# Normed rows through DRAM and transposing DMAs, and a step that opens with the out projections

**Profile.** How to read it: one execution, slowest core, us unless ns; L and a number is a source line. 1 busy time by engine, 2 the same in 40 slices (tenths; PEclk the granted TensorE clock), 3 DMA queues, 4 the chain that set the end, 5 groups by cost and what they waited for, 6 DMA issues and landing times.

```text
span 2146.8 us, 56260 instructions; the slowest of 8 cores (2132.1 to 2146.8 us)
## 1 busy us (share of the span) xinstructions
PE 2076.8 (97%) x21462; PEld 1301.2 (61%) x21462; DVE 1122.5 (52%) x1943; ACT 1334.5 (62%) x1372; POOL 552.3 (26%) x685
## 2 busy tenths in 40 slices
PE   7999999999999979999999999999999999999998
PEld 4555666566665556656566566675665756656665
DVE  3465665666665345545455354553454535535554
ACT  2687888888887846565655756657566575573111
POOL 4222228888887210010100101101011010110110
PEclk9999999999999989999999999999999999999999
DMA  9447574444546632413223231240332313214221
GB/s 154 96 147 177 162 205 145 142 137 136 149 139 154 172 109 91 119 53 104 74 91 101 63 104 65 88 121 28 102 94 72 102 43 99 89 56 121 89 68 41
DMA packets 144662, 230.86 MB, mean 108 GB/s; under 512 B 77456, under 2 KB 96016, under 8 KB 143888
## 3 DMA queue, kind: packets, MB, share of 16 engines
q1 hardware_dynamic: 137584, 210.48, 32.8%
q0 software_dynamic: 6816, 16.78, 5.0%
HBM read 195.75 MB, written 39.86 MB: 110 GB/s over the span
## 4 chain that ended last, share of the span: by engine, by line
PE 87%; ACT 3%; DMA 3%; DVE 3%; issue 2%; POOL 1%; SPq 0%; DVEq 0%; ACTq 0%; POOLq 0%
PE mm L924 19%; PE mm L948 19%; PE sc L854 14%; PE pv L878 11%; PE mm L776 11%; PE mm L790 5%; PE mm L897 5%; ACT pb L1246 3%; DMA wr<-w_up 1%; ACT L1246 1%; PE mm L910 1%; DMA wdn_s<-wter 1%; DMA xT<-xt 1%; PE mm L805 1%; DMA wup<-wup_s 0%
## 5 line engine op out<-in xcount | busy, mean ns | idle before, releaser
L1246 ACT ACTIVATE pb<-sc,bias 128x1024 bf16<-128x1024 f32 (+1 forms) x1088 | 1145.8, 1087 | 342.0 <-PE sc L854 323.6
L948 PE MATMUL mm<-wdn,hT 128*128 128x512 fp8e4 x2048 | 482.9, 380 | 0.0
L924 PE MATMUL mm<-xnT,wup 128*128 128x256 bf16 x4096 | 460.3, 275 | 4.2 <-DMA wup<-wup_s 2.3
L924 PEld LDWEIGHTS mm<-xnT,wup 128*128 128x128 fp8e4 x4096 | 401.9, 99 | 56.2 <-issue 6.7
L878 PEld LDWEIGHTS pv<-vs,pb 128*128 128x128 bf16 x8376 | 348.4, 98 | 141.1 <-issue 29.8
L878 PE MATMUL pv<-vs,pb 128*128 128x65 bf16 x8376 | 382.4, 194 | 20.2 <-DVE pb L1065 12.2
L1257 ACT ACTIVATE hT<-mm 128x512 bf16<-128x512 f32 x256 | 152.7, 597 | 364.1 <-PE mm L924 363.9
L948 PEld LDWEIGHTS mm<-wdn,hT 128*128 128x128 bf16 x2048 | 182.2, 98 | 263.2 <-issue 76.7
L776 PE MATMUL mm<-xT,wq 128*128 128x512 bf16 x1024 | 307.8, 389 | 17.4 <-DMA xT<-xt 13.9
L854 PE MATMUL sc<-qt,kt 64*128 64x512 bf16 (+3 forms) x1152 | 209.8, 370 | 4.2 <-ACT pb L1246 4.0
L1325 POOL TENSOR_SCALAR wneg<-wr,thr 128x512 bf16<-128x512 f32 x128 | 211.1, 1658 | 4.4 <-DVE thr L1109 2.4
(11 more groups left out here) (72 smaller groups left out, 1295.0 us busy)
## 6 DMA issues: line engine op xcount, KB each, us to landing
wup<-wup_s SPq DMA_DIRECT2D x128, 512.0 KB, 4.3
wr<-w_up SPq DMA_DIRECT2D x64, 512.0 KB, 4.2
wr<-w_down SPq DMA_DIRECT2D x64, 512.0 KB, 4.1
yb<-x SPq DMA_DIRECT2D x32, 512.0 KB, 3.4
out<-yb SPq DMA_DIRECT2D x32, 512.0 KB, 2.6
xT<-xt POOLq DMA_DIRECT2D x16, 512.0 KB, 35.1
att_s<-ast SPq DMA_DIRECT2D x64, 128.0 KB, 2.6
wq<-w_qkv POOLq DMA_DIRECT2D x24, 256.0 KB, 7.0
```

Source lines behind the costliest of these rows:

```text
L924: ins = e.matmul(mm[k][:, 256 * b:256 * b + 256], wup8[:, (2 * g + b) % 16, ch, :], xnT[:, ch, :], start=(ch == 0), stop=(ch == 7))
L948: ins = e.matmul(mm[k][:], hT[:, fb, 128 * (i % 2):128 * (i % 2) + 128], wdn8[:, fb, 512 * h:512 * h + 512], start=(fb == 0), stop=(fb == ...
L1246: e.activation(pb[:, u % NPB, :, off:512], sc[u % 2][:, :, off:512], AF.Exp, bias=bias[:, col:col + 1], scale=0.125).then_inc(exp_done, 1)
```

**Starting point.**

| what | value |
| --- | --- |
| time, median of 3 executions | 2151.13 us (2147.51 to 2306.02) |
| the profiled execution: its time, and the span of its slowest core | 2148.53 us, 2146.8 us |
| TensorE busy with matmuls | 2076.8 us, 97% of the span |
| ScalarE, VectorE, GpSimd busy | 62%, 52%, 26% |
| granted TensorE clock, mean of the slowest core | 0.990 |
| share of TensorE in the chain that ended last | 87% |
| transposes of the normed rows, L910: share of that chain | 1% |
| idle time of TensorE before L910 | 1.9 us behind `xn`, 2.7 us of issue |
| store of 128 KB of attention output to DRAM, from issue to landing | 2.6 us median |
| transposing load `aT<-att_s` of 512 rows by 128 columns, from issue to landing | 3.3 us median |

**Computes.**

```
# per core: x (4096, 1024); 16 heads of 64, causal attention
q, k, v = split(x @ w_qkv)
att     = softmax(mask(q @ k.T / 8)) @ v
x1      = layernorm(x + att @ w_out)                     # "ln1"
xn      = x1 / (rms(x1) + 1e-8)
h       = gelu(xn @ ternary(w_up).T)                     # 1024 -> 4096, "up"
hn      = h / (rms(h) + 1e-8)
out     = layernorm(x1 + hn @ ternary(w_down).T)         # "down", "ln2"
```

**Modification.** The transposes on TensorE and the copies of VectorE are removed. After both row tiles of a step are normed, each `xn` tile is stored to DRAM (`xn_s`), and SyncE issues eight transposing DMAs of 256 rows by 128 columns from there into `xnT`, for which the up projection waits. The order in a step becomes: first out projection, `sums`, second out projection, then both down projections. In step 16 the first down projection, with the `sums` woven in, stays ahead of the out projections; in step 18 the `sums` come first, ahead of both down projections. The loads of the attention output are issued pair by pair as they are stored, not eight at once, from four buffers instead of two, and none of them inside step 15. In the first part, score blocks of pair 0 in chunks 0 to 4 are issued two at a time instead of one.

```diff
                     put("unpark", 2)
             if js[-1] == 4 * c + 2:
                 put("att_out", p, c)
-                outs[c] += 1
-                load_att()
-        outs, next_att, opened = [0] * NCH, [0, 0], [True]
-        def load_att():
-            c = next_att[0]
-            if (opened[0] and c < NCH and outs[c] == NP
-                    and next_att[1] == c):
-                put("load_att", c)
-                next_att[0] += 1
+                stored.append((p, c))
+                if c == NCH - 1 and p == 2:
+                    free[0] = 0
+                load_att(1)
+        stored, free, opened = deque(), [-1], [True]
+        def load_att(keep):
+            due = [x for x in list(stored)[:len(stored) - keep]
+                   if opened[0] and x[1] == free[0]]
+            for x in due:
+                stored.remove(x)
+                put("load_att", *x)
         def drain(lag, more):
             while pend and len(pend) > lag + more * (
...
                 for m in range(4):
                     load_q(m)
-        for n in range(0, len(first), BATCH):
-            batch = first[n:n + BATCH]
+        n = 0
+        while n < len(first):
+            size = 2 if first[n][0] == 0 and first[n][1] < 5 else BATCH
+            batch = first[n:n + size]
+            n += size
             for p, c, js in batch:
                 ready(p, c)
             wide = 0.0
...
             work.pull(rate * wide)
             if p > 0 or c >= 4:
                 side_pull(side_pace * wide)
-            drain(LAG, 3 - BATCH)
+            drain(LAG, 3 - size)
         work.finish()
         while pend:
             emit_pv()
+        load_att(0)
         def proj(i):
...
                 give("proj", i, h)
                 yield 4 * MM512
             if i % 4 == 3:
-                next_att[1] += 1
-                load_att()
+                free[0] += 1
+                load_att(0)
             put("ln1", i)
             def normed():
                 put("normed", i)
                 seen.add(("xn", i))
+                if i % 2 == 1:
+                    put("load_xn", i // 2)
             work.defer(6, normed)
-        def xn_trans(i):
-            while ("xn", i) not in seen:
+        def up(s):
+            while ("xn", 2 * s + 1) not in seen:
                 work.tick()
-            take("xn_trans", i)
-            put("xn_trans", i)
-            give("xn_trans", i)
-            yield 8 * MM128
-        def up(s):
-            opened[0] = False
             masks(len(self.units))
             for g in range(16):
                 take("up", s, g)
                 put("up", s, g)
                 give("up", s, g)
-                if g == 0:
+                if g == 1:
                     while pend:
                         emit_pv()
                 n = 8 * s + g // 2 + 4
                 if g % 2 == 1 and n < 128:
                     put("load_up", n, None)
             opened[0] = True
-            load_att()
+            load_att(0)
         def sums(s):
             take("sums", s)
...
         todo = deque(u for c, p in entries if c > 0
                      for u in self.att_units([p], c))
         filler = [0.0, 0.0] + [
-            32 * MM512 + 16 * MM128
+            32 * MM512
             + (s > 2) * (60 + 128 * MM512) for s in range(2, 16)]
         share = len(todo) / sum(filler)
         owed = 0.0
         for s in range(2, 19):
-            gens, late = [], []
             half = s - 2
             prev = s - 3
-            if 0 <= prev < 16:
+            gens = []
+            opened[0] = s != 15
+            down_first = s == 16
+            if 0 <= prev < 16 and down_first:
                 gens.append(woven(down(2 * prev), 3, sums(prev)))
             if 0 <= half < 16:
-                gens += [proj(2 * half), proj(2 * half + 1)]
-                trans = [xn_trans(2 * half), xn_trans(2 * half + 1)]
-            else:
-                trans = []
+                gens.append(proj(2 * half))
+            if 0 <= prev < 16 and not down_first:
+                gens.append(sums(prev))
+            if 0 <= half < 16:
+                gens.append(proj(2 * half + 1))
+            if 0 <= prev < 16 and not down_first:
+                gens.append(down(2 * prev))
             if 0 <= prev < 16:
-                gens.append(woven(down(2 * prev + 1), 5, *trans))
-            else:
-                late = trans
+                gens.append(down(2 * prev + 1))
             work.add(*gens)
             if s < 16:
                 owed += share * filler[s]
...
                     while pend:
                         work.pull(2 * MM512)
                         emit_pv()
-                work.add(*late)
             work.finish()
             if 0 <= half < 16:
                 up(half)
...
     vs = sb(ctx, "vs", [128, 4, NT, 130], BF16)
     pb = sb(ctx, "pb", [128, NPB, 2, 512], BF16)
     qs = sb(ctx, "qs", [128, NQS, 512], BF16)
-    ast = sb(ctx, "ast", [128, 2, 4, 128], BF16)
+    ast = sb(ctx, "ast", [128, 4, 4, 128], BF16)
     k0 = sb(ctx, "k0", [128, 1024], BF16)
...
                             stop=(ch == 7))
                     if half == 1:
                         ins.then_inc(filled[k], 1)
-                elif kind == "xn_trans":
-                    i = row[1]
-                    k, n = fill["xn_trans", i]
-                    w.wait_ge(emptied[k], n - 1)
-                    w.wait_ge(xn_done, i + 1)
-                    for ch in range(8):
-                        ins = e.transpose(mmb[k][:, 128 * ch:128 * ch + 128],
-                                          xn[:, i % 2, 128 * ch:128 * ch + 128],
-                                          idn[:])
-                    ins.then_inc(filled[k], 1)
                 elif kind == "up":
                     s, g = row[1:]
                     k, n = fill["up", s, g]
                     w.wait_ge(emptied[k], n - 1)
-                    for i in (2 * s, 2 * s + 1):
-                        ki, ni = fill["xn_trans", i]
-                        w.wait_ge(emptied[ki], ni)
+                    w.wait_ge(xn_in, 128 * (s + 1))
                     w.wait_ge(*turn(up_in, 8 * s + g // 2))
                     for b in range(2):
                         for ch in range(8):
...
                     ).then_inc(dve_link, 1)
                     w.wait_ge(dve_link, links)
                     a = n_att[p, c] - 1
-                    if a >= 2:
-                        w.wait_ge(*turn(ast_out, a - 2))
-                    dst = bass.AP(ast, 512 * (a % 2),
-                                  [[1024, 128], [64, 2], [128, 4], [1, 64]])
+                    if a >= 4:
+                        w.wait_ge(*turn(ast_out, a - 4))
+                    dst = bass.AP(ast, 512 * (a % 4),
+                                  [[2048, 128], [64, 2], [128, 4], [1, 64]])
                     e.tensor_tensor(
                         dst,
                         bass.AP(pv, 0, [[1024, 128], [512, 2], [66, 4],
...
                     s = st[:, i % 4]
                     w.wait_ge(ln1_done, i + 1)
                     if i >= 2:
-                        k, n = fill["xn_trans", i - 2]
-                        w.wait_ge(filled[k], n)
+                        w.wait_ge(*turn(xn_out, i - 2))
                         k, n = fill["sums", i // 2 - 1]
                         w.wait_ge(filled[k], n)
...
                     e.tensor_scalar(yb[:, i % 4], yb[:, i % 4], s[:, 12:13],
                                     s[:, 18:19], ALU.subtract, ALU.mult
                                     ).then_inc(x1_done, 1)
-                elif kind == "xn_trans":
-                    i = row[1]
-                    k, n = fill["xn_trans", i]
-                    w.wait_ge(filled[k], n)
-                    if i >= 2:
-                        ku, nu = fill["up", i // 2 - 1, 15]
-                        w.wait_ge(filled[ku], nu)
-                    e.tensor_copy(
-                        xnT[:, :, 128 * (i % 2):128 * (i % 2) + 128],
-                        mmb[k][:, 0:1024].rearrange("p (c n) -> p c n", n=128)
-                    ).then_inc(emptied[k], 1)
                 elif kind == "up":
                     s, g = row[1:]
                     k, n = fill["up", s, g]
...
                                 q_h[p - G1 + 1, :, 512 * c:512 * c + 512]
                                 ).then_inc(turn(qs_in, m)[0], 16)
                 elif kind == "load_att":
-                    c = row[1]
-                    for p in range(NP):
-                        w.wait_ge(*turn(ast_out, n_att[p, c] - 1))
+                    p, c = row[1:]
+                    w.wait_ge(*turn(ast_out, n_att[p, c] - 1))
                     if c > 0:
                         k, n = fill["proj", 4 * c - 1, 1]
                         w.wait_ge(filled[k], n)
                     else:
                         w.wait_ge(pv_done, att_end(2))
-                    for p in range(NP):
+                    e.dma_start(
```

(33 more changed lines are left out.)

**Forecast.** TensorE was taken to bound the kernel. Its terms, -14.4 + 11 + 7 + 2.6, gave +6 us, lowered to +2 us for shorter loads: 2153 us, no measurable change, between 2138 and 2170 us.

**Outcome.** Run time went up by 1.2%.

The changed kernel takes 2177.36 us (median of 4 executions, 2175.62 to 2179.17) against 2149.68 us for the kernel before in the same session: a ratio of 1.0122, with a 95% interval of 1.009 to 1.0154. It is 28 us slower, within the 2% that were called no change, and outside the stated range of 2138 to 2170 us. In some executions the cores of one die ran longer at a lower clock; all ratios here leave these out, the medians do not, and where no median is quoted the time is the ratio times the time of the kernel before.

The account below looks back on a forecast made before the run.

Parts of the forecast that it names:

- -14.4 + 11 + 7 + 2.6: TensorE's time in us: transposes removed, later up projections in steps 2 and 16, bare sums in step 18; together +6 us.
- the 4 us taken off the sum: Transposing loads of normed rows, shorter than the attention's, were to bring +6 us down to +2 us.
- the way of the normed rows: Out projections' end to normed row, store, eight issues, landing: 20 to 23 us, bare in step 2 (11 us) and 16 (7 us).
- the 14.4 us that the transposes would give: On TensorE, 32 removed groups of eight transposes, each holding the chain for 0.45 us, were to save 14.4 us.
- the 2.6 us of step 18: In step 18 TensorE waits 3 us from up projection to sums, no longer hidden by matmuls: about 2.6 us more than before.
- The way to the slower side: Sums waiting for VectorE, or loads queued behind stores on SyncE, cost every step 3 us or more: time near 2200 us.

**Why the prediction was wrong.**

The prediction was 2153 us, no measurable change; measured were 2177 us, 1.2% slower. The main cause is TensorE standing idle in three places, with no other work to fill the wait: 12.2 us ahead of the first out projection, for the load of the last block of attention output (9.2 to 12.2 us over the eight cores), and 15.8 and 6.6 us ahead of the up projections of steps 2 and 16, for the normed rows. With that load issued as soon as its block was stored, and with the rows of steps 2 and 16 alone transposed on TensorE again, the kernel took 2144.79 us, 0.9982 of the time before (0.9971 to 0.9992), while the other 14 steps kept the way through DRAM and the new order.

**The step that failed first: the sum "-14.4 + 11 + 7 + 2.6" has no term for the loads of the attention output.** The forecast let their new issue, pair by pair, pass without a price, though the diff holds the newest stored block back until another is stored. In the first chunk that next block comes only at the end of the first part: its store is issued at 768.71 us, the held load at 769.39 us, and TensorE starts at 778.32 us, 12.2 us idle. The kernel before had issued all eight loads between 736.14 and 746.82 us, under other work, as its timeline of SyncE shows:

```profile
736.14 10.68 SPq L1473 DMA_TRANSPOSE aT<-att_s  x8
```

With that one load issued at once and nothing else altered, the changed kernel went from 1.0122 to 1.0061 of the time before, about 13 us. It then took 2163.15 us, inside the 2138 to 2170 us that were forecast, so the term that the sum lacked was enough to carry the time out of them.

**Mis-sized: the 4 us taken off the sum.** The sum came to +6 us, and the forecast went by +2 because a load of half the rows should be shorter. Its issue was not: SyncE spent 1.21 us on a transposing issue of 256 rows and 1.18 us on one of 512 rows in the same kernel.

**Right: the way of the normed rows, and that nothing covers it in steps 2 and 16.** The forecast had 20 to 23 us from the end of the out projections to the up projection, and up projections 11 and 7 us later in these steps. On core 7 it was 20.1 us in step 2 (788.3 to 808.4), and the two steps grew by 12.6 and 7.6 us; the wait in step 16 was 6.6 us. With these two steps back on TensorE the ratio fell from 1.0122 to 1.0027, 20 us. The other steps hide the way behind two down projections, as was said: the view of the waits shows two for `xnT`, these. What the forecast left out in step 16 is the clock behind the wait. The up projection took 30.2 us there, against 27.96 us in step 17 at full clock (us, busy, granted clock, DMA share, GB/s):

```profile
2038.20:2068.40 30.20, 30.18 (x257) 0.93 0.49 153
```

The Trainium skill, "Advanced Engine Details and Errata", section "X-Bar Transpose (TRN2)", says that transposing DMAs are as fast as regular ones. The trace agrees for the landing: in the changed kernel a transposing load of 128 KB of attention output landed 2.7 us behind its issue, a plain load of 128 KB of queries 3.0 us (medians). It differs in the issue: SyncE spent 1.21 us on a transposing load of normed rows and 0.34 us on a plain store of them. Eight such issues were 10.3 of the 13.8 us from the last normed row to the up projection of step 2.

**Mis-sized: the 14.4 us that the transposes would give.** Steps 3 to 15 were to save 26 groups x 0.45 = 11.7 us and saved 7.7 on core 7 (1157.9 to 1150.2 us). TensorE's busy time fell by 13.0 us there (1135.9 to 1122.9), a little more than forecast; what the sum left out is new idle time. With the out projections and the sums at the head of the step, TensorE waits 0.61 us in each of these steps for VectorE to empty the bank of the first out projection, 7.9 us in all. The scores' idle time rose from 8.6 to 12.2 us, while that of the value matmuls fell from 10.5 to 6.2 us and that of the up projections from 2.8 to 1.0. Together the idle time rose by 5.4 us (21.9 to 27.3), and -13.0 + 5.4 = -7.6 us, against the 7.7 us saved. The rows of the kernel before for this sum (idle us after the second bar):

```profile
L924 PE MATMUL mm<-xnT,wup 128*128 128x256 bf16 x3329 | 372.1, 274 | 2.8 <-DMA wup<-wup_s 2.0 <-ACT hT L1257 0.5
L878 PE MATMUL pv<-vs,pb 128*128 128x65 bf16 x4032 | 167.2, 194 | 10.5 <-DVE pb L1065 6.6 <-DVE ast L1084 3.8
L854 PE MATMUL sc<-qs,kt 64*128 64x512 bf16 (+3 forms) x1086 | 161.4, 366 | 8.6 <-ACT pb L1246 8.5
L897 PE MATMUL mm<-wo,aT 128*128 128x512 bf16 x416 | 99.2, 380 | 0.0
```

That the way through DRAM gains at all in these steps is shown by transposing all steps on TensorE in the new order: 1.0123 of the time before, against 1.0027 with only steps 2 and 16 on TensorE. It also shows that the other edits are not free: with all transposes on TensorE in both, steps 3 to 15 took 1171.6 us in the new order, whose pacing does not count the transposes, against 1157.9 us before the change.

**Mis-sized: the 2.6 us of step 18.** The wait for the sums was 3.0 us on every core, as forecast. On three cores (0, 2 and 4) the step grew by 2.6 us, as the sum had it; on the five others, core 7 among them, by 5.4 to 5.8 us. What the five lost beyond the forecast is TensorE's clock. The window of the last down projections of the changed kernel, core 7 and then core 0 (us, busy, granted clock, DMA share, GB/s):

```profile
2136.50:2166.70 30.20, 30.20 (x129) 0.92 0.05 18
...
2133.60:2161.40 27.80, 27.80 (x130) 1.00 0.05 20
```

After the same wait, core 7 got a mean clock of 0.92 and took 2.4 us longer than core 0 at full clock: from 2136 to 2140 us its granted clock was 0.50, that is 1.2 GHz, and from 2142 us on it was full. The Trainium skill, "TensorE: Matmul & The Clock Gate", section "HAM oscillation — how this bites in real kernels", tells of matmuls that start cold, at the lower clock, behind a wait; these rows agree on core 7, and core 0 shows that a wait of the same 3 us does not always cost that. No run here tried the last step in its old order.

The way to the slower side that was named, 3 us in every step from VectorE or from queued loads, came only as the 0.61 us in a step told above: steps 3 to 15 got faster all the same. What the score blocks issued two at a time did was not tried alone; on core 7 the first part ended 3 us earlier, without the wait (778.3 - 12.2 = 766.1 against 769.1), but over the eight cores the medians are 765.3 and 765.0 us, so no effect of theirs is shown.

**What to carry to other kernels.**

When work moves from the bounding engine to a chain of store, issue and load, follow the chain once for each kind of step: the steps at either end, where no filler follows, pay its full length, and they alone can outweigh what all the others gain. Read a rule such as "hold the newest back until the next one is stored" for the last element of each group, whose next one may be far away. Price reordered loads as well as moved work.

**What was not expected of the hardware.**

A transposing issue took SyncE 1.21 us for 256 rows, no less than the 1.18 us (changed kernel) to 1.23 us (kernel before) for 512, so half the size did not halve it. And the clock behind an idle stretch was not the same from kernel to kernel, or from core to core: the first up projection of core 7 ran at a mean of 0.84 in the changed kernel and 0.94 with the held load issued at once, and behind the 3 us wait of the last step core 7 had 0.92 where core 0 had 1.00; five of the eight cores lost clock there and three did not.
